# A two-layer decoder: value rows, z products and context copies at other steps, and two of three turned-group copies of the second attention on VectorE

## What was changed

It does four things. The value rows of every sequence but the first are made at steps 15, 18 and 19 in the first attention and 10, 13 and 14 in the second, in place of 2, 3 and 4; TensorE waits for their read before the first product with the values, and no longer before the scores. In the state-space stage the z products (entries 4 to 7 of `pX`) are issued at unit 8, in place of 8, 8, 9, 9, and the first two x products at unit 9 in place of 10. ScalarE copies the context (`C`) before the exponential of its step and not after it. In the second attention VectorE copies turned groups 0 and 1 of each quad, and ScalarE only group 2.

```diff
 AT = {
-    "V": (2, 3, 4),
-    "Vc": (2, 3, 4),
+    "V0": (2, 3, 4),
+    "V": ((15, 18, 19), (10, 13, 14)),
...
-    "pX": (10, 10, 11, 11, 8, 8, 9, 9),
+    "pX": (9, 9, 11, 11, 8, 8, 8, 8),
...
+ON_DVE = ((), (0, 1))
...
+        def values_at(g, layer):
+            for kc in range(KC):
+                for b in pre(g, AT["V0"][kc]):
+                    if b == 0:
+                        yield b, kc
+                for b in pre(g, AT["V"][layer][kc]):
+                    if b > 0:
+                        yield b, kc
...
@@ order(), pe_attn, dve_attn: values_at in place of the loop over AT["V"], AT["Vc"]
@@ pe_scores
-                for name in ("K1", "V2", "Q0", "Q1"):
+                for name in ("K1", "Q0", "Q1"):
                     a.wait_read(pe, b, name)
@@ pe_values
             if qd == 0:
+                a.wait_read(pe, b, "V2")
                 wait(pe, a.cT_ready, b)
...
+        def dve_probs(dve, a, n, r):
+            b, qd = divmod(n, QUADS)
+            name = f"T{qd}{r}"
+            dve.wait_ge(a.prod_full, a.full(b, name))
+            wait(dve, a.av_full, n - 1)
+            nc.vector.tensor_copy(aT[:, n % 2, r * QUAD * S:(r + 1) * QUAD * S],
+                                  ps[:, a.bank(b, name), 0:QUAD * S]).then_inc(a.freed(b, name), 1)
@@ act_attn
+                for b in fin(g, AT["C"]):
+                    act.wait_ge(a.av_full, (b + 1) * QUADS)
+                    nc.scalar.activation(cT[:, b % 2], ps[:, 4, 0:4 * S], ACT.Copy).then_inc(a.cT_ready, 1)
                 if has_head(g):
                     act_exp(act, a, g)
-                if i and has_quad(n - 1):
+                if i and has_quad(n - 1) and i - 1 not in ON_DVE[a.layer]:
                     act_probs(act, a, n - 1, i - 1)
                 for c in range(KD):
                     for b in pre(g, AT["Kc"][c]):
                         act_k(act, a, b, b % 2, c)
-                for b in fin(g, AT["C"]):
-                    act.wait_ge(a.av_full, (b + 1) * QUADS)
-                    nc.scalar.activation(cT[:, b % 2], ps[:, 4, 0:4 * S], ACT.Copy).then_inc(a.cT_ready, 1)
@@ dve_attn
                 dve_quad(dve, a, g)
+                n, i = divmod(g, QUAD)
+                if i and has_quad(n - 1) and i - 1 in ON_DVE[a.layer]:
+                    dve_probs(dve, a, n - 1, i - 1)
```

More of the change, by code:

```diff
@@ L369, in order @@
                             yield b, f"K{c}"
-                    for kc in range(KC):
-                        for b in pre(g, AT["V"][kc]):
-                            yield b, f"V{kc}"
+                    for b, kc in values_at(g, self.layer):
+                        yield b, f"V{kc}"
                     if L0:
@@ L656, in pe_attn @@
                         pe_k(pe, a, b, b % 2, c)
-                for kc in range(KC):
-                    for b in pre(g, AT["V"][kc]):
-                        pe_v(pe, a, b, b % 2, kc)
+                for b, kc in values_at(g, a.layer):
+                    pe_v(pe, a, b, b % 2, kc)
                 if a.layer == 0:
@@ L1018, in dve_attn @@
                         dve_mask(dve, a, b, b % 2)
-                for kc in range(KC):
-                    for b in pre(g, AT["Vc"][kc]):
-                        dve_v(dve, a, b, b % 2, kc)
+                for b, kc in values_at(g, a.layer):
+                    dve_v(dve, a, b, b % 2, kc)
                 if a.layer == 0:
```

## The program it belongs to

```python
x = layernorm(x + ssm(x))                       # small linear scan
x = layernorm(x + cross_attention_0(x, ctx))    # softmax, clipped at 1e-12
x = layernorm(x + top2_of_8_experts(x))
x = layernorm(x + mamba_4_layers(x))            # selective scan, d_inner 512, state 16
x = layernorm(x + cross_attention_1(x, ctx, mask))
x = layernorm(x + quantised_gated_ffn(x))

def cross_attention(q, ctx):                    # 16 heads
    qh, kh, vh = heads(q @ Wq + bq), heads(ctx @ Wk + bk), heads(ctx @ Wv + bv)
    p = softmax(qh @ kh.T / 4 [masked in layer 1])
    return merge(p @ vh) @ Wo + bo

def mamba_layer(x):
    xi, z = split(rms(x) @ W_in.T)              # the x products and the z products
    xc = silu(conv4(xi))
    delta, B, C = ...(xc)
    h[t] = exp(delta * A) * h[t-1] + (delta * xc) * B[t]
    y = sum_n(h * C) + D * xc
    return x + (y * silu(z)) @ W_out.T
```

## Where the time went without the edit

| what | value |
| --- | --- |
| time, median of 3 runs | 1505.81 us (1505.13 to 1505.91) |
| the profiled execution's own time, and its span | 1501.88 us, 1500.2 us |
| busy: TensorE, VectorE, GpSimd, ScalarE | 78%, 74%, 57%, 53% |
| granted TensorE clock over the span | 0.907 |
| chain that ended last: VectorE, TensorE, GpSimd, ScalarE | 30%, 28%, 24%, 10% |
| copies of turned groups (L740), ScalarE | x192, 97.3 us, 507 ns each |
| state-space scans of L1646, VectorE | x96, 1805 ns each; idle before them 39.6 us |

### One profiled run, no edit

How to read it: one execution, slowest core, us unless ns; L and a number is a source line. 1 busy time by engine, 2 the same in 40 slices (tenths; PEclk the granted TensorE clock), 3 DMA queues, 4 the chain that set the end, 5 groups by cost and what they waited for, 6 DMA issues and landing times.

```text
span 1500.2 us, 17292 instructions
## 1 busy us (share of the span) xinstructions
PE 1174.3 (78%) x5946; PEld 682.8 (46%) x5946; DVE 1107.9 (74%) x1598; ACT 789.9 (53%) x1749; POOL 857.6 (57%) x745
## 2 busy tenths in 40 slices
PE   6688888877587878878878788888867678887765
PEld 3455555533243544435444344444434444555444
DVE  3667777575889989799897998979993455545548
ACT  1455555565367656575565755757441344444553
POOL 5600000102597988979889798897992233333414
PEclk9899999989699999999999999999989888898975
DMA  6000010001403204032040230402202100000000
GB/s 194 21 11 11 11 63 1 1 1 70 148 1 132 83 1 188 4 123 92 0 177 14 85 130 0 177 15 84 93 0 64 49 15 15 15 15 2 1 1 22
DMA packets 21028, 79.88 MB, mean 53 GB/s; under 512 B 4274, under 2 KB 7418, under 8 KB 19962
## 3 DMA queue, kind: packets, MB, share of 16 engines
q1 hardware_dynamic: 20942, 78.79, 14.8%
HBM read 77.55 MB, written 1.23 MB: 53 GB/s over the span
## 4 chain that ended last, share of the span: by engine, by line
DVE 30%; PE 28%; POOL 24%; ACT 10%; issue 5%; DMA 4%; SPq 0%; DVEq 0%; POOLq 0%; ACTq 0%
PE ps L513 26%; POOL arena L1561 13%; POOL arena L1572 7%; DVE ps L1642 5%; DVE hstat L942 4%; DMA arena<-bc_scratch 3%; DVE arena L1644 3%; DVE arena L1607 3%; ACT arena L730 3%; DVE arena L1646 2%; DVE arena L929 2%; PE ps L577 2%; ACT L508 2%; DVE arena L994 1%; ACT ps L1461 1%
## 5 line engine op out<-in xcount | busy, mean ns | idle before, releaser
L513 PE MATMUL ps<-arena 128*32 128x100 f32 (+11 forms) x3188 | 488.6, 387 | 112.0 <-ACT arena L730 33.3
L1561 POOL TENSOR_TENSOR arena<-arena 128x1600 f32<-128x1600 f32 x128 | 456.5, 3577 | 65.6 <-DVE ps L1642 44.4
L513 PE MATMUL ps<-arena,ident 128*128 128x400 f32 x1024 | 395.8, 536 | 106.2 <-POOL arena L1572 64.4
L513 PEld LDWEIGHTS ps<-arena 128*32 128x32 f32 (+10 forms) x3188 | 247.8, 148 | 305.1 <-issue 113.9
L1461 ACT ACTIVATE ps<-arena 128x400 f32<-128x400 f32 x512 | 282.8, 589 | 179.1 <-DVE arena L1644 137.1
L513 PEld LDWEIGHTS ps<-arena,ident 128*128 128x128 f32 x1024 | 201.4, 202 | 285.7 <-DVE arena L1644 58.4
L1642 DVE TENSOR_TENSOR_SCAN ps<-ps,arena 128x800 f32<-128x800 f32 x160 | 291.4, 1821 | 17.6 <-POOL arena L1561 9.3
L730 ACT ACTIVATE arena<-ps,hstat 100x361 f32<-100x361 f32 x256 | 143.9, 563 | 187.2 <-DVE hstat L942 187.2
L488 POOL TENSOR_SCALAR stat<-stat 100x1 f32<-100x1 f32 (+1 forms) x44 | 8.8, 200 | 338.7 <-DVE stat L469 338.1
L1646 DVE TENSOR_TENSOR_SCAN arena<-ps,arena 128x800 f32<-128x800 f32 x96 | 168.6, 1805 | 39.6 <-ACT ps L1461 37.4
L1572 POOL TENSOR_TENSOR arena<-arena 128x1600 f32<-128x1600 f32 x48 | 171.4, 3572 | 8.5 <-DVE arena L1646 8.5
(11 more groups left out here) (182 smaller groups left out, 1093.8 us busy)
## 6 DMA issues: line engine op xcount, KB each, us to landing
arena<-bc_scratch SPq DMA_DIRECT2D x64, 800.0 KB, 6.6
arena<-in_ctxT SPq DMA_DIRECT2D x16, 361.0 KB, 3.0
arena<-in_w_in SPq DMA_DIRECT2D x4, 1024.0 KB, 8.1
arena<-in_expT SPq DMA_DIRECT2D x1, 2048.0 KB
arena<-in_w_out SPq DMA_DIRECT2D x4, 512.0 KB, 3.4
arena<-in_mask SPq DMA_DIRECT2D x8, 141.0 KB
wo<-in_L_Wo SPq DMA_DIRECT2D x2, 512.0 KB
arena<-in_xT SPq DMA_DIRECT2D x1, 800.0 KB
```

The lines of the kernel that those rows point to most:

```text
L513: return nc.tensor.matmul(outp, lhsT, rhs, start=first, stop=last)
L1561: nc.gpsimd.tensor_tensor(bx[:, unit % BX].rearrange("p (j t) -> p j t", j=SEGMENT), bbc[:, nq].rearrange("p (j t) -> p j t", j=SEGMENT), ...
```

## A guess before measuring

No engine was taken to bound the kernel alone; in each stage a chain hops between engines issuing in order. Gains of 24 + 12 + 6 = 42 us gave 1464 us from 1505.8, range 1438 to 1490.

## On the chip

The edit saved 4.8% of the run time.

The changed kernel takes 1435.9 us (median of 4 runs, 1433.01 to 1437.61) where the kernel before, run beside it, takes 1505.86 us: ratio 0.9521, 95% interval 0.9483 to 0.9559. That is 70 us less, 28 us more than forecast, and 2 us under the range.

The account below looks back on a forecast made before the run.

Parts of the forecast that it names:

- State-space stage: 24 us forecast: State-space stage: z products ahead of the reduction fill TensorE's wait, keeping about 3.5 us in each of seven rounds, about 24 us.
- First attention: 6 us forecast: First attention: copying the context before the exponential frees it from VectorE's delayed maximum; TensorE waits 18.8 us; 6 us taken.
- a later exponential: First attention: part of the gain from the earlier context copy comes back as a later exponential; no separate size given.
- Two copies on VectorE, which idles at that point, shorten the chain by about 0.7 us: Second attention: two copies on VectorE shorten the exponentials' chain about 0.7 us in most waiting quads; part of 12 us.
- Value rows moved to later quads fill lighter steps: Second attention: value rows made in later quads fill lighter steps; part of the 12 us, no size of its own.
- the 12 us: Second attention: forecast gain from two copies on VectorE and value rows moved to later quads, together 12 us.
- The way to the other side: Second attention loses some 25 us to 64 VectorE copies, GpSimd retakes nearly all 24 us; about 1515 us; slower 0.06.

## Afterwards

### Why the prediction was wrong

The direction was right, and two of three stages came out near their forecast. The time was missed because the second attention was sized at 12 us and lost 28.6, and the step on its value rows was a wrong one: they were held to be a matter of TensorE's load, and what cost was VectorE's wait for their buffer.

**The main cause of the measured outcome** is that two waits of VectorE were taken out. In the second attention the value rows' copy stood at step 2 in VectorE's order while the buffer it writes came free at step 4; everything behind it (the reciprocals for GpSimd, the maximum for the next exponentials) was late, once in each of six sequences, after waits of 41.3 us in all. Moving the value rows, alone, shortened the stage from 292.4 to 258.5 us and the kernel from 1506.4 to 1470.5 us. Putting only them back in the changed kernel cost 23.8 us of the stage, and a third buffer at the old steps gave 21.4 of those back, so the buffer, and not the load of the quad, was what cost. The gain came with a higher TensorE clock: with the value rows moved alone the granted clock of the stage rose from 0.86 to 0.91, and TensorE was busy 203.4 us for the same 1904 matmuls, against 225.6. How much of the 33.9 us this makes is not shown. In the state-space stage the z products stood behind a reduction that waited for GpSimd; putting the z and the first x products back, alone, made the stage 25.9 us longer.

**State-space stage: 24 us forecast, 25.4 measured.** The step was that the z products ahead of the reduction end VectorE's idle time before its scans, some 5 us in each of seven rounds, and that about 3.5 us of each stay as a gain, because the y product then waits for the delayed reduction. VectorE's wait of 37.4 us before its scans went, the wait before the y product grew from 3.7 to 21.2 us, and 25.4 / 7 = 3.6 us a round were gained. That the figures meet so closely is in part luck: the two waits alone leave less (37.4 - 17.5, or 19.9 us), GpSimd's wait for VectorE's scans also fell, by 28.6 us, and by other kernels with the same code in this stage the gain is up to 33 us.

**First attention: 6 us forecast, 9.9 measured.** The step was that the context copy ahead of the exponential frees TensorE from a wait. With that copy put back, TensorE waited 12.6 us for it instead of 1.5, and the stage grew by 12.6 us. The prediction started from a wait of 18.8 us, which is the figure for both attentions; the first has 14.6 us of it. It took a part back for a later exponential. The runs show none there (TensorE's wait for the exponentials is 1.7 us with the copy early or late), but 5.4 us at the copies of turned groups, whose wait is 12.3 us with the context copy early and 6.9 us with it late. The miss of 3.9 us is smaller than the 6.9 us by which this stage varies from one kernel to the next with the same code in it.

**Second attention, the step that failed with the copies: "Two copies on VectorE, which idles at that point, shorten the chain by about 0.7 us in most of the quads where TensorE waits for the exponentials or for the rescaled rows behind them".** The chain of exponentials did become shorter: TensorE's wait for it was 7.8 us with VectorE copying and 12.8 us with ScalarE copying. But VectorE also makes the reciprocals, in order, and the wait for the rows that GpSimd scales with them was 16.8 us instead of 6.8. On balance the kernel with all copies on ScalarE took 1428.3 us, 7.6 us less than the changed one. Of these only 3.5 us lie in the second attention, and that is no more than TensorE's shorter busy time there (207.4 against 210.8 us, at granted clocks of 0.90 and 0.89). So whether the copies cost a little or nothing stays open; that they give most of the stage's gain is ruled out. With the value rows at their old steps the copies and the earlier context copy together gave 4.8 us (292.4 to 287.6), and no run divides these.

**Second attention, the step that failed with the value rows: "Value rows moved to later quads fill lighter steps".** It was a part of the 12 us, taken as a balance of TensorE's load, and it measured 33.9 us alone. With the value rows at their old steps and a third buffer for them the load of the quads is as before, and the stage took 266.2 us, against 263.8 with them moved: without the buffer wait, the difference that is left for the lighter steps is 2.4 us. For this stage the prediction read only the waits of TensorE, which show little of it: TensorE's own wait for the value copies (L906) is 3.9 us in the stage. The wait was VectorE's, 47.7 us before L906 in all, and it reached TensorE through ScalarE and GpSimd, under the names of the exponentials and of the scaled rows. The rows that release it are named as TensorE's matmul line, which looks like the data; it was the reader of the old buffer. The Trainium skill, in Perfetto Trace Analysis, Optimization Strategy, says that the same gap repeating, on the engine that should be saturated, can mean that there is not enough memory for the next tile's buffer. The runs agree about the buffer: the gap came once in each of six sequences, and a third buffer took away 21.4 us. They differ about the engine: the gap stood on VectorE, which was busy for 140.7 us, or 48%, of the stage.

**The way to the other side**, that 64 copies delay VectorE's maxima and reciprocals by 25 us and GpSimd takes the rest back, was in part right in its mechanism and much too large in its size: the copies do delay the reciprocals (10.0 us more of TensorE's wait for GpSimd), but the stage is only 3.5 us longer with them, and in the state-space stage GpSimd took back nothing of the kind. The range reached down to 1438 us, 26 us below the forecast. The second attention alone gained 16.6 us more than forecast, the first 3.9 and the state-space stage 1.4; with the 6 us between the medians and the profiled executions that is just outside.

### What to carry to other kernels

A copy that has to wait for a buffer holds up every instruction behind it on its engine, so look up at which step the old content is read for the last time, and put the copy behind that step, or add a buffer. When a wait view names a matmul line, compare the end of the matmul that made the data with the end of the wait: if the data was there long before, the wait is for the buffer. A wait can cost more than its length, as TensorE's clock fell behind five of the six stalls here. Moving short work to an idle engine pays only if nothing that a third engine waits for stands behind it; read the waits of all engines in a stage, not of the busiest one alone.

### What the runs showed of the hardware

TensorE's granted clock was 1.00 before a stall of the kernel before, and 0.50 for about 6 us after it had idled for 2.82 us; four transposes of 100 x 100 took 0.51 us at the one and 0.90 us at the other. In the second attention the 1904 matmuls kept TensorE busy for 203.4 us at a mean granted clock of 0.91 and for 229.7 us at 0.83.

A copy of 128 x 400 fp32 values out of PSUM takes 568 ns on VectorE and 507 ns on ScalarE, the mean of 64 and of 128 copies in the kernel after. The Trainium skill, in VectorE: DVE Perf Modes, the table of the section on the TRN2 errata, has 120 + 400 cycles at 0.96 GHz for the one and 172 + 400 at 1.2 GHz for the other, an estimate of 542 and 477 ns; both measured values lie 5 to 6% above it, and the order of the two engines agrees.
